# A two-layer convolution and mixture-of-experts kernel on one core: the last loop reordered, and the routing plan moved ahead of three package splits

## The chip, the cores and the metric

The kernel runs on 1 core of a Trainium2 chip. The metric is the device time of one execution, in microseconds. The core's engines are PE (TensorE, matrix products), DVE (VectorE), ACT (ScalarE), POOL (GpSimd) and SP (SyncE, which here only issues DMAs). Each runs its own instruction stream in order; between engines and DMAs there are semaphores. A DMA issue occupies the engine that issues it, and the instructions behind it on that engine wait.

## The reference

x has 64 x 32 x 512 numbers, cond 64 x 64. Everything is float32.

```
x = x + L0_ffn(L0_cond(x, cond))
x = x + L1_ffn(L1_cond(x, cond))

L0_cond, L1_cond: out = x
  for w, b, mw, mb, typ in 4 layers ('same', 'upsample', 'same', 'downsample'):
    s = style @ mw.T + mb                          # 64 samples x 32 channels
    weight = SCALE * w * s[:, None, :, None]       # an own 32 x 32 x 3 kernel per sample
    weight = weight * rsqrt(sum(weight^2, (2, 3)) + eps)
    out = conv1d(out, weight) + b                  # x2 up with blur, or /2 down with blur

L0_ffn: 16 experts, top 4, and a shared expert, for 2048 rows of 512
    scores = sigmoid(x @ gate_w.T) + bias
    topk_w, topk_idx = top_k(scores, 4);  topk_w /= sum(topk_w)
    out = sum over the 4 experts of  w_e * ((silu(x @ Wg_e.T) * (x @ Wu_e.T)) @ Wd_e.T)
    out = out + (silu(x @ Sg.T) * (x @ Su.T)) @ Sd.T

L1_ffn: a linear layer and 8 low-rank experts of rank 16, top 2
    out = x @ W_base.T + b_base
    route_w = top 2 of softmax(x @ W_gate.T), normed to a sum of 1
    out = out + 16 / 16 * sum over e of  ((x @ A_e.T) * route_w_e) @ B_e.T
```

## The kernel before

The 2048 rows are 16 groups (g) of 128 rows; a group holds four samples of 32 channels, and its row length is 512. The four convolutions of a layer are folded into one composite kernel per sample, built on the chip and used as block-diagonal matrices of 128 x 128, five steps and two column pairs each. A product of float32 numbers is three products of high and low halves in a faster number form (PARTS), so most operands exist twice: ACT makes the high half from a PSUM bank, DVE subtracts it and leaves the low half (`x_high`, `x_low`, `xt_high_of`, `xt_low_of`, `zt_high`, `zt_low`). PE needs both.

Each engine has one hand-written program, and the order of the calls in it is the order of the work. The stages, in order:

- **Convolution of layer 0**, the gate scores and the choice of 4 experts for each group.
- **Shared stage**: 16 tiles (one per group) in 8 pairs h go through the shared expert: transposition (xT), products with gate and up, silu and product (z), transposition (zT), product down, and `rows_and_x`, which adds x to the result on DVE (`ty`). ACT stores that sum (`save`) and loads the next x tile (`x_tile_of`). Beside it the routing plan is made on DVE: `last_place`, `plan_padding`, `plan_starts`, `plan_packages`, `plan_rows`, `plan_table`, one call behind each of the first six pairs (the list `between` of `tiles`). POOL scatters the rows to their experts' places by indirect DMAs, and splits the weights of each expert (a package) into high and low halves (`split_pack`), which are loaded by `load_pack`.
- **Expert stage**: 80 tiles of 128 sorted rows through their experts. In front of it stand `a3_high` and `a3_low`, a first step of layer 1's composite kernels.
- **Build**: layer 1's composite kernels for all 16 groups, on PE, ACT and DVE, in steps k = -2 to 7. In the same steps POOL gathers for each group the four expert rows of each token (`gather`, four indirect DMAs), and DVE adds them up (`combine`: four operations on 128 x 512), after which SP writes the sum to memory as the input of layer 1. BUILD_SUMS says which sums stand in which step: one in the first four, two in the later five, 14 in all. DVE keeps two gather buffers: the gather of g+2 waits for the sum of g.
- **Last loop**: turns i = 0 to 9. Turn i applies the convolution of layer 1 to groups 2i and 2i+1 (`apply`, 30 products each), and handles the linear and low-rank part of the groups before. DVE chooses the two low-rank experts in `largest`, `likeliest`, `weigh`, `rank_low`, and `result` adds PE's sums to the residual (`yo`). In turns 1, 3 and 5 (ENDS) the corrections at the ends of the rows are computed too, in four stages. SP loads the input of the convolution (`load_x1`) and writes each group's composite kernel into the block-diagonal matrix (`place_kernel`: 8 DMAs of 80 KB), loads the residual, and stores the result. There are two buffers of the matrix, one for even and one for odd groups, so a group's kernel is placed once the group two before has been applied (it waits for `conv_bank1`). POOL adds the bias to the residual (`add_bias`).

The order of PE in a turn before is: apply(2i), the low-rank products of the turn before, base products of 2i-2 and 2i-1 (the linear layer, 12 products of 512 columns each), apply(2i+1), the gate products. On DVE a turn begins with xt_low, then x_low of group 2i+2, then `result`.

## Time and profile before

| | us |
|---|---|
| median of 3 runs | 1068.74 |
| lowest and highest | 1064.27 and 1069.59 |
| the profiled execution, its own time | 1064.72 |
| its span in the trace | 1062.9 |
| PE busy (share of the span) | 910.1 (86%) |
| DVE busy | 480.5 (45%) |
| POOL busy | 440.5 (41%) |
| ACT busy | 351.8 (33%) |

The span has these stages, by the first instructions of each in the trace: convolution of layer 0 to 228, the shared stage to 343.8, the experts to 763, the build to 851, and the last loop to 1062.9. The shares above are means over stages that have different limits; each stage is read by itself. "PEclk" in a row is the granted clock of TensorE as a share of full speed. In a timeline a row merges neighbouring instructions of one form (x30), and the bracket at its end is the idle time of that engine just before and what ended it.

### The profile page before, as it was taken

Reading aid. Unit: us, or ns where it says so; the run is one execution under the profiler, and the core shown is the slowest. Engines: PE = TensorE matmul, PEld = TensorE weight load, DVE = VectorE, ACT = ScalarE, POOL = GpSimd, SP = SyncE. Lnnn points to the kernel's source line nnn. Section 1 sums busy time; section 2 is a strip of 40 time slices with the busy share of each in tenths; the row PEclk is TensorE's granted clock in tenths of the full one; section 3 lists DMA queues with packets and bytes.
Section 4 is the critical chain, followed back from the end, with each engine's and each line's share of the span. In section 5 each row is a group of like instructions: output and inputs, shape, how many; then the busy total and the mean of one; then the engine's idle time right before and its main releaser. Section 6 shows DMA issues by size and latency. Waiting matters only on the chain.

```text
span 1062.9 us, 17633 instructions
## 1 busy us (share of the span) xinstructions
PE 910.1 (86%) x5022; PEld 777.6 (73%) x5023; DVE 480.5 (45%) x1351; ACT 351.8 (33%) x927; POOL 440.5 (41%) x392
## 2 busy tenths in 40 slices
PE   5878888877896799999979999999887578688887
PEld 5778888865675677777757777777677577577776
DVE  6733345345565433233213233232378855444555
ACT  3344444331221233333323433433343122123321
POOL 4523244459684440449699930000077722000011
PEclk9989899868998899999989999999898669899999
DMA  6667698877895546548667434334389875545551
GB/s 160 168 174 180 194 284 256 262 241 242 275 323 151 139 101 176 158 102 238 184 179 224 143 107 110 99 115 128 105 239 304 276 220 141 138 125 145 139 149 68
DMA packets 125921, 190.39 MB, mean 179 GB/s; under 512 B 19760, under 2 KB 68912, under 8 KB 125488
## 3 DMA queue, kind: packets, MB, share of 16 engines
q1 hardware_dynamic: 78672, 85.27, 30.7%
q0 software_dynamic: 21216, 70.57, 22.0%
q10 hardware_dynamic: 25984, 33.96, 9.1%
q8 instruction: 24, 0.39, 0.2%
q14 instruction: 25, 0.20, 0.1%
HBM read 108.92 MB, written 59.83 MB: 159 GB/s over the span
## 4 chain that ended last, share of the span: by engine, by line
PE 54%; DVE 9%; DMA 5%; SPq 5%; POOL 3%; issue 2%; ACT 2%; ACTq 1%; DVEq 0%; POOLq 0%
PE bank L712 45%; SPq L402 4%; PE bank L1207 4%; DMA xrow<-x_rows 3%; DVE csum L1765 2%; PE bank L1225 2%; POOL pack L1927 1%; PE bank L722 1%; DVE A L661 1%; PE bank L832 1%; DMA gath<-tile_y,yslot 1%; POOL gath L2037 1%; DMA x_rows<-csum 1%; DMA csum<-token_y 1%; POOL pack L1924 1%
## 5 line engine op out<-in xcount | busy, mean ns | idle before, releaser
L712 PE MATMUL bank<-pack,xT 128*128 (+1 forms) x1344 | 374.5, 420 | 38.2 <-DVE yo L1833 18.1
L712 PEld LDWEIGHTS bank<-pack,xT 128*128 128x128 f32 x1344 | 249.6, 197 | 87.6 <-DVE yo L1833 18.9
L712 PE MATMUL bank<-pack,zT 128*128 (+1 forms) x576 | 155.8, 407 | 21.4 <-DVE zT L1698 21.4
L712 PE MATMUL bank<-xin,composite 128*128 128x256 f32 x960 | 137.8, 307 | 15.0 <-DMA composite<-kernels 14.8
L712 PEld LDWEIGHTS bank<-pack,zT 128*128 128x128 f32 x576 | 107.5, 192 | 54.1 <-DVE zT L1698 22.7
L1693 DVE TENSOR_TENSOR xT<-bank,xT 128x512 fp32r<-128x512 f32 x96 | 66.2, 691 | 178.3 <-ACT xT L972 178.1
L712 PEld LDWEIGHTS bank<-xin,composite 128*128 128x128 f32 x960 | 133.0, 218 | 18.0 <-DMA composite<-kernels 17.1
L722 PE MATMUL bank<-A,back_taps 128*128 128x224 f32 (+2 forms) x720 | 113.3, 316 | 27.4 <-DVE A L661 22.7
L722 PEld LDWEIGHTS bank<-A,back_taps 128*128 128x128 f32 x720 | 105.8, 209 | 31.0 <-DVE A L661 25.7
L1927 POOL TENSOR_TENSOR pack<-rawp,pack 128x1552 fp32r<-128x1552 f32 (+1 forms) x28 | 91.9, 3284 | 3.1
L1977 POOL DMA_INDIRECT sorted_x<-prow,slot x64 | 62.7, 980 | 72.0 <-DVE slot L1536 47.8
L2020 POOL TENSOR_TENSOR res<-res,bb 128x512 f32<-128x512 f32 x16 | 20.4, 1288 | 169.7 <-DMA res<-x_rows 169.7
L972 ACT ACTIVATE xT<-bank 128x512 fp32r<-128x512 f32 x96 | 57.0, 596 | 90.6 <-PE bank L1207 41.0
L2037 POOL DMA_INDIRECT gath<-tile_y,yslot x64 | 69.1, 1079 | 30.4 <-issue 17.2
L1703 DVE TENSOR_TENSOR z<-bank,sg 128x256 f32<-128x256 f32 x96 | 40.7, 424 | 89.3 <-ACT sg L982 89.3
L1924 POOL CAST pack<-rawp 128x1552 fp32r<-128x1552 f32 (+1 forms) x28 | 39.0, 1394 | 95.9 <-PE bank L712 55.1
L987 ACT ACTIVATE ty<-bank 128x512 f32<-128x512 f32 x80 | 47.8, 598 | 87.6 <-PE bank L712 87.6
L982 ACT ACTIVATE sg<-bank 128x256 f32<-128x256 f32 x96 | 37.0, 385 | 105.6 <-PE bank L712 105.6
L633 ACT ACTIVATE crow<-bank,out_scale 128x254 f32<-128x254 f32 x64 | 32.4, 558 | 108.0 <-PE bank L712 85.8
L695 DVE TENSOR_TENSOR xin<-xrow,xin 128x512 fp32r<-128x512 f32 x24 | 16.6, 692 | 103.0 <-ACT xin L610 103.0
L1698 DVE TENSOR_TENSOR zT<-bank,zT 128x256 fp32r<-128x256 f32 x96 | 40.3, 420 | 47.8 <-ACT zT L977 47.8
L1207 PE MATMUL bank<-con,tin 128*128 128x128 f32 x384 | 61.5, 285 | 0.0
(295 smaller groups left out, 1129.3 us busy)
## 6 DMA issues: line engine op xcount, KB each, us to landing
tin<-sorted_x SPq DMA_DIRECT2D x80, 256.0 KB, 3.1
tile_y<-ty ACTq DMA_DIRECT2D x80, 256.0 KB, 3.6
rawp<-in_packs POOLq DMA_DIRECT2D x53, 256.0 KB, 5.4
rawp<-in_packs POOLq DMA_DIRECT2D x12, 528.0 KB, 7.3
composite<-kernels SPq DMA_DIRECT2D x72, 80.0 KB
raw<-in_packs POOLq DMA_DIRECT2D x20, 256.0 KB, 5.8
composite<-kernels1a SPq DMA_DIRECT2D x64, 80.0 KB, 2.8
composite<-kernels1b SPq DMA_DIRECT2D x64, 80.0 KB, 2.1
```

Source lines behind the costliest of these rows:

```text
L402: eng.dma_start(kernel0[64 * q + C * b:64 * q + C * b + C, u, pair, :, b, :].bitcast(F), src[:, first:first + STEPS5 * 2 * PART2] .rearran ...
L712: mm = pe.matmul(dst, lhs(p), rhs(q), start=start and k == 0, stop=stop and k == n - 1)
L722: mm = pe.matmul(dst, lhs(p), rhs(q), start=k == 0, stop=k == n - 1, skip_group_check=True)
L972: act.activation(xT[:, u, 0, :, :].rearrange("p c t -> p (c t)"), bank[6 + u][:, :], ACT.Copy)\
L987: act.activation(ty[:, u, :], bank[4 + u][:, :], ACT.Copy).then_inc(s_ty, 1)
L1207: mm = pe.transpose(bank[6 + u][:, j * P:(j + 1) * P], tin[:, u, j * P:(j + 1) * P], ident)
L1693: tt(xT[:, u, 1, :, :].rearrange("p c t -> p (c t)"), bank[6 + u][:, :], xT[:, u, 0, :, :].rearrange("p c t -> p (c t)").bitcast(F), SUB). ...
L1703: tt(z[:, u, :], bank[u][:, I0:GU], sg[:, u, :], MUL).then_inc(s_tz, 1)
L1924: pool.tensor_copy(pack[:, place(m), 0, cols], raws[RAW[m]][:, cols]).then_inc(s_pk_hi, 1)
L1927: ins = pool.tensor_tensor(pack[:, place(m), 1, cols], raws[RAW[m]][:, cols], pack[:, place(m), 0, cols].bitcast(F), SUB)
L1977: pool.indirect_dma_start(out=xs, out_offset=bass.IndirectOffsetOnAxis(ap=slot[:, g, k:k + 1], axis=0), in_=prow[:, u, :], in_offset=None) ...
L2037: pool.indirect_dma_start(out=gath[:, u, k, :], out_offset=None, in_=ys, in_offset=bass.IndirectOffsetOnAxis(ap=yslot[:, g, k:k + 1], axis ...
```

## The change

It moves work; almost nothing is computed otherwise.

1. **Build and last loop.** Each build step has one sum (`combine(k + 1)`), so nine stand in the build, and the seven of groups 9 to 15 stand in turns 0 to 3 of the loop. `result` on DVE stands ahead of `x_low` of group 2i+2, which moves behind `likeliest`. The kernels of odd groups are placed from POOL instead of SP. PE's base products of 2i-1 move behind apply(2i+1). SP loads the convolution's input for turn i+2 at the end of turn i; before, it loaded that for turn i+1 at the start of turn i. On ACT the exponents stand ahead of x_high.
2. **Shared stage.** The plan's parts stand behind pairs 0 to 3 (one, one, two and two of them) instead of 0 to 5. On POOL the padding and the wait for the plan stand ahead of the splits of packages 1 to 3. `rows_and_x(h-1, 1)` stands behind the first xt_low of pair h+1, and `rows_and_x(h, 0)` behind the second; on ACT the saves and loads move with them. `last_ranks` and `total` write to columns of bank 3 instead of waiting for the sums with x.
3. `a3_high` and `a3_low` of layer 1 move from the start of the expert stage to its end.

The core of the diff:

```diff
-        BUILD_SUMS = {-1: (0,), 0: (1,), 1: (2,), 2: (3,), 3: (4, 5), 4: (6, 7), 5: (8, 9), 6: (10, 11), 7: (12, 13)}
-        EARLY_SUMS = 14
+        EARLY_SUMS = 9
-        SUMS = {0: (14,), 1: (15,)}
+        SUMS = {0: (9, 10), 1: (11, 12), 2: (13, 14), 3: (15,)}
...
@@ SP, last loop
             for i in range(NB + 2):
-                for u in range(2):
-                    if 2 * i + 2 + u < NG:
-                        load_x1(2 * i + 2 + u)
                 if i + 1 < NB:
                     place_kernel(sp, 1, 2 * i + 2)
...
                 for g in SUMS.get(i, ()):
                     summed(g)
-                if i + 1 < NB:
-                    place_kernel(sp, 1, 2 * i + 3)
+                for u in range(2):
+                    if 2 * i + 4 + u < NG:
+                        load_x1(2 * i + 4 + u)
...
@@ ACT, shared stage
+                for h in range(n):
+                    if h + 1 < n:
+                        xt_high(h + 1, 0)
+                    if h > 0:
+                        save(h - 1, 1, ytok, 2 * h - 1)
+                        x_tile_of(h, 1)
+                    zt_high(h, 0)
+                    silu(h, 1)
...
@@ PE, last loop
                 if i > 0:
+                    if i in ENDS:
+                        pe.wait_ge(s_xtl[1], 2 * i)
+                        ends_sums(pe, ENDS[i], 0)
                     low_rank(i - 1)
...
-                    base_products(2 * i - 1)
                     if i in ENDS:
                         ends_sums(pe, ENDS[i], 2)
                 if i < NB:
-                    apply(pe, 1, 2 * i + 1, (lambda: ends_sums(pe, ENDS[i], 3)) if i in ENDS else None)
+                    apply(pe, 1, 2 * i + 1)
+                if i in ENDS:
+                    ends_sums(pe, ENDS[i], 3)
+                if i > 0:
+                    base_products(2 * i - 1)
...
@@ DVE, shared stage
+                for h in range(n):
+                    if h + 1 < n:
+                        xt_low(h + 1, 0)
+                    if h > 0:
+                        rows_and_x(h - 1, 1)
+                    zt_low(h, 0)
+                    gated(h, 1)
...
-            tiles(0, NG // 2, last_choose,
-                  (lambda: last_place(LAST + 1), plan_padding, plan_starts, plan_packages, plan_rows, plan_table),
-                  rows_and_x)
+            shared_tiles({0: (lambda: last_place(3, (I0, I0 + E0)),), 1: (plan_padding,), 2: (plan_starts, plan_packages),
+                          3: (plan_rows, plan_table)})
+            tiles(NG // 2, TILES // 2, (plan_results, plan_results_rows))
             a3_low(dve, NB)
-            tiles(NG // 2, TILES // 2, None, (plan_results, plan_results_rows))
...
@@ DVE, build and last loop
-                for g in BUILD_SUMS.get(k, ()):
-                    combine(g)
+                if k >= -1:
+                    combine(k + 1)
...
-                if i + 1 < NB:
-                    x_low(dve, 1, 2 * i + 2)
                 if i > 1:
                     for u in range(2):
                         late1(i - 2)[4](u)
...
                     likeliest()
-                    if i in ENDS:
-                        ends_evict(dve, link, ENDS[i], 2)
+                if i + 1 < NB:
+                    x_low(dve, 1, 2 * i + 2)
...
+                for n, g in enumerate(SUMS.get(i, ())):
+                    combine(g)
...
@@ POOL, shared stage
-            for m in range(EARLY_PACKS, 3):
-                split_pack(m)
-                load_pack((2, 5, 3)[m])
             scatters(NB - 1)
...
-            split_pack(3)
-            load_pack(6)
             pool.wait_ge(s_route, 1)
+            for m in range(EARLY_PACKS, 4):
+                split_pack(m)
+                load_pack((2, 5, 3, 6)[m])
...
@@ POOL, build and last loop
-            for g in range(NG - 1):
+            for g in range(EARLY_SUMS + 2):
                 gather(g)
-            for g in range(2):
-                add_bias(g)
-            gather(NG - 1)
-            for g in range(2, NG):
-                add_bias(g)
+                if g == 3:
+                    place_kernel(pool, 1, 1)
+            for i in range(NB + 1):
+                for g in SUMS.get(i, ()):
+                    if g + 2 < NG:
+                        gather(g + 2)
+                if i > 0:
+                    for u in range(2):
+                        add_bias(2 * i - 2 + u)
+                if 2 * i + 3 < NG:
+                    place_kernel(pool, 1, 2 * i + 3)
```

What this makes of the engines' orders is shown at three places. A row is a line of the kernel, the operation, and in brackets the semaphores waited for.

**SP and POOL in the last loop.** On SP before, in turn 2: the kernel of an odd group ends one turn, then come the convolution's input for the next two groups (`xrow<-x_rows`), and the kernel of the next even group.

```order
L402 DMA composite<-kernels1a 32x5x128 [waits conv_bank1,a0_ready]
L402 DMA composite<-kernels1a 32x5x128 x7
L419 DMA xrow<-x_rows 64x2x512 [waits x_low1,x1_saved2]
L419 DMA xrow<-x_rows 64x2x511
L419 DMA xrow_b<-x_rows 64x2x512 [waits x_low1,x1_saved3]
L419 DMA xrow_b<-x_rows 64x2x511
L402 DMA composite<-kernels1a 32x5x128 [waits conv_bank1,a0_ready]
L402 DMA composite<-kernels1a 32x5x128 x7
L513 DMA res<-x_rows 128x512 [waits out_rows,x1_saved2]
L513 DMA res<-x_rows 128x512 [waits out_rows,x1_saved3]
```

On SP after, in the same turn, one kernel is left, with the residuals, the results and the sums between it and the inputs:

```order
L401 DMA composite<-kernels1a 32x5x128 [waits conv_bank1,a0_ready]
L401 DMA composite<-kernels1a 32x5x128 x7
L512 DMA res<-x_rows 128x512 [waits out_rows,x1_saved2]
L512 DMA res<-x_rows 128x512 [waits out_rows,x1_saved3]
L516 DMA out<-yo 128x512 [waits out_rows] x2
L501 DMA x_rows<-csum 128x512 [waits combined] x2
L418 DMA xrow<-x_rows 64x2x512 [waits x_low1,x1_saved0]
L418 DMA xrow<-x_rows 64x2x511
L418 DMA xrow_b<-x_rows 64x2x512 [waits x_low1,x1_saved1]
L418 DMA xrow_b<-x_rows 64x2x511
```

On POOL after, in turns 0 to 2, the odd kernels stand behind gathers and the bias; before, POOL had no `composite` row there:

```order
L2074 DMA gath<-tile_y,yslot 128x512 [waits combined] x36
L401 DMA composite<-kernels1a 32x5x128 [waits conv_bank1,a0_ready]
L401 DMA composite<-kernels1a 32x5x128 x7
L2074 DMA gath<-tile_y,yslot 128x512 [waits combined] x8
L2057 TENSOR_TENSOR res<-res,bb 128x512 [waits residual_in0]
L2057 TENSOR_TENSOR res<-res,bb 128x512 [waits residual_in1]
L401 DMA composite<-kernels1a 32x5x128 [waits conv_bank1,a0_ready]
L401 DMA composite<-kernels1a 32x5x128 x7
L2074 DMA gath<-tile_y,yslot 128x512 [waits combined] x4
L2057 TENSOR_TENSOR res<-res,bb 128x512 [waits residual_in0]
L2057 TENSOR_TENSOR res<-res,bb 128x512 [waits residual_in1]
L401 DMA composite<-kernels1a 32x5x128 [waits conv_bank1,a0_ready]
```

The eight odd kernels have left SP's queue and joined POOL's; the inputs went behind the stores.

**DVE in the last loop.** Before, in a turn's first half, `xin<-xrow,xin` (x_low of the next even group) stands ahead of the two `yo`:

```order
L701 TENSOR_TENSOR xT<-bank,xT 128x2x128 [waits xt_high1]
L701 TENSOR_TENSOR xT<-bank,xT 128x2x128
L695 TENSOR_TENSOR xin<-xrow,xin 128x2x256 [waits x_high1]
L1833 TENSOR_TENSOR yo<-bank,res 128x512 [waits residual_and_bias,out_saved0,layer1_sums]
L1833 TENSOR_TENSOR yo<-bank,res 128x512 [waits residual_and_bias,out_saved1,layer1_sums]
```

After, it stands behind the choice of the experts:

```order
L701 TENSOR_TENSOR xT<-bank,xT 128x2x128
L1867 TENSOR_TENSOR yo<-bank,res 128x512 [waits residual_and_bias,out_saved0,layer1_sums]
L1867 TENSOR_TENSOR yo<-bank,res 128x512 [waits residual_and_bias,out_saved1,layer1_sums]
L1819 COPY low<-bank 128x136 [waits gate_sums1]
...
L1840 TENSOR_TENSOR lg<-lg 128x2 [waits low_rank_steps]
L1841 MAX_INDEX i8b<-lg 128x8 x2
L695 TENSOR_TENSOR xin<-xrow,xin 128x2x256 [waits x_high1,low_rank_steps]
```

The two `yo`, which free the banks of PE's base products, no longer stand behind an operation that waits for SP's load.

**ACT in the shared stage.** Before, in a pair of tiles, the first transposed z follows the transposed x directly, and a save stands behind the second x:

```order
L972 ACTIVATE xT<-bank 128x512 [waits tile_xt]
L976 ISA
L977 ACTIVATE zT<-bank 128x256 [waits tile_zt]
L981 REGISTER_ALU
L982 ACTIVATE sg<-bank 128x256 [waits tile_up]
```

After, a save and a load stand between them:

```order
L970 ACTIVATE xT<-bank 128x512 [waits tile_xt]
L993 DMA token_y<-ty 128x512 [waits tile_y]
L997 DMA x_tile_72<-in_x 128x512
L975 ACTIVATE zT<-bank 128x256 [waits tile_zt]
L980 ACTIVATE sg<-bank 128x256 [waits tile_up]
```

So zT of pair h's first tile now waits, on ACT, for the sum with x of the tile before (`tile_y`).

## Rows read from the trace of the kernel before

**Rows 1.** Windows of build and last loop, core 0.

```profile
core 0: us, PE busy (x) PEld busy (x) DVE busy (x) ACT busy (x) POOL busy (x), PEclk, DMA share, GB/s
763.00:851.00 88.00, 62.61 (x402) 60.59 (x400) 70.74 (x162) 27.45 (x67) 60.28 (x64) 0.83 0.85 266
869.00:1063.00 194.00, 159.01 (x980) 140.82 (x980) 97.21 (x373) 50.56 (x188) 24.16 (x20) 0.91 0.48 129
```

**Rows 2.** Chain of waits in turn 2: start us, us, what.

```profile
901.17 0.59 SPq L402
...
906.38 0.62 SPq L419
...
907.04 4.15 DMA xrow<-x_rows
...
912.51 0.69 DVE yo L1833
...
913.25 2.07 PE bank L712 x4
```

**Rows 3.** Windows of turns 2 to 6, columns as in rows 1.

```profile
897.20:927.40 30.20, 20.33 (x119) 17.70 (x118) 14.14 (x42) 7.22 (x27) 2.53 (x2) 0.83 0.48 128
927.40:955.50 28.10, 23.85 (x159) 21.57 (x158) 13.27 (x61) 7.18 (x27) 2.51 (x2) 0.94 0.48 123
955.50:978.40 22.90, 19.17 (x119) 17.04 (x118) 10.99 (x37) 7.16 (x27) 2.53 (x2) 0.93 0.55 149
978.40:1004.10 25.70, 22.58 (x159) 20.32 (x158) 14.55 (x61) 7.18 (x27) 2.59 (x2) 1.00 0.52 134
1004.10:1027.20 23.10, 19.45 (x121) 17.34 (x120) 11.06 (x37) 7.43 (x28) 2.58 (x2) 0.93 0.57 149
```

**Rows 4.** PE's timeline in turn 7: start us, us, engine, line, operation.

```profile
1026.96 3.86 PE L712 MATMUL bank<-xin,composite 128*128 128x256 f32 x30
...
1045.21 0.66 PE L782 MATMUL bank<-con,crow 128*128 128x128 f32 x4 [1.33 <-ACT crow L641]
```

**Rows 5.** DVE's timeline in the build.

```profile
797.48 0.94 DVE L661 SCALAR_TENSOR_TENSOR kernels1a<-bank,mod_s,kernels1a 128x288 fp32r<-128x288 f32 x2
...
810.86 3.12 DVE L1765 SCALAR_TENSOR_TENSOR csum<-gath,wnow,csum 128x512 f32<-128x512 f32 x4 [2.19 <-DMA csum<-token_y]
...
834.02 3.11 DVE L1765 SCALAR_TENSOR_TENSOR csum<-gath,wnow,csum 128x512 f32<-128x512 f32 x4 [2.70 <-DMA gath<-tile_y,yslot]
...
848.66 0.94 DVE L661 SCALAR_TENSOR_TENSOR kernels1b<-bank,mod_s,kernels1b 128x288 fp32r<-128x288 f32 x2
```

**Rows 6.** POOL's timeline in the shared stage, DMA issues.

```profile
246.21 2.46 POOL L1918 DMA_DIRECT2D raw<-in_packs  x4
...
296.11 2.10 POOL L2001 DMA_INDIRECT sorted_x<-zero,padi  x1 [0.30 <-issue]
```

**Rows 7.** Line L402's DMA issues: ns min/median/max, first and last start.

```profile
L402 SPq DMA_DIRECT2D composite<-kernels1a x64: 590/605/1899, 785.0 to 930.9; - x64
```

**Rows 8.** The page's DMA issues: count, KB each, median us to landing.

```profile
composite<-kernels1a SPq DMA_DIRECT2D x64, 80.0 KB, 2.8
```

**Rows 9.** PE's groups from 236 to 343.8: busy us, mean ns, idle before.

```profile
L712 PE MATMUL bank<-pack,zT 128*128 128x512 f32 x96 | 29.4, 448 | 19.5 <-DVE zT L1698 19.5
```

**Rows 10.** PE's timeline in the shared stage and at its end.

```profile
260.96 2.93 PE L712 MATMUL bank<-pack,zT 128*128 128x512 f32 x6 [6.40 <-DVE zT L1698]
...
351.70 4.66 PE L712 MATMUL bank<-pack,xT 128*128 x12 [6.91 <-DVE xT L1693]
```

**Rows 11.** DVE's timeline in the shared stage and at its end.

```profile
295.30 0.69 DVE L1709 TENSOR_TENSOR ty<-bank,x_tile 128x512 f32<-128x512 f32 x1 [0.56 <-PE bank L712]
...
322.60 3.41 DVE L1668 CAST tab<-tabf 1x240 int32<-1x240 f32 x1
...
346.04 4.85 DVE L661 SCALAR_TENSOR_TENSOR A<-k,scl,A 128x192 fp32r<-128x192 f32 x2 [1.39 <-ACT A L569]
```

**Rows 12.** ACT's timeline around 297.

```profile
297.51 0.60 ACT L972 ACTIVATE xT<-bank 128x512 fp32r<-128x512 f32 x1 [3.24 <-issue]
```

112 lines of the change are left out of this document (65 added, 47 removed).

## The prediction

> **What bounds the kernel now.** I read the page's shares first: PE is busy 86% of the span, so the question is where PE waits. Then the windows by stage. In the build DVE is busy 70.74 of 88.00 us and PE 62.61: DVE sets the pace there. In the last loop PE is busy 159.01 of 194.00 at a clock of 0.91, DVE 97.21, POOL only 24.16 [rows 1]: no engine is full, so something is late in each turn. The chain of waits names it, in turn 2: eight issues of a kernel's placement on SP from 901.17, the input's two issues behind them, the input's landing 4.15 us after 907.04, then x_low, and only then the sums yo at 912.51, which free the banks for PE's base products at 913.25 [rows 2]. PE is released by an addition that doesn't need the input at all; it merely stands behind x_low in DVE's order. Last I read the turns one by one. They take 28.1 and 25.7 us with the corrections of the row ends, 30.2, 22.9 and 23.1 without [rows 3]. The last turn that applies the convolution has nothing late but a wait of 1.33: from 1026.96 to the last product of its second apply, 1045.21 + 0.4, it takes 18.65 [rows 4]; less the 1.33 that is 17.3 at full clock. I take 17.3 as what a plain turn costs PE by itself.
>
> **The build.** A sum's four operations take 3.12 us on DVE; with two small ones around them I count 3.5. Between the last pieces of kernel 5 at 797.48 and those of kernel 15 at 848.66 are five steps, 51.2 us [rows 5]. In four of them a second sum goes: 14.0. With it go two waits of a second sum for its gather or its loaded row, 2.19 and 2.70 [rows 5], since the gather then has a whole step, (51.2 - 18.9) / 5 = 6.5 us. 14.0 + 4.9 = 18.9, so the loop starts 19 us earlier. The sums aren't gone; they are priced in the loop below. One odd placement joins POOL here behind a gather: it is covered, since POOL's gather (four issues; 60.28 us for 64 instructions [rows 1] are some 4 for four) may take two steps, 13, with its landing; without that cover it costs its 4.9 of issue (priced below).
>
> **The last loop, turns 0 and 1.** Their 46 us (from 851 [rows 1] to 897.2 [rows 3]) have two and two sums now, instead of one and one. DVE is busy 13 to 15 us of 26 to 30 in turns with a row end or a sum's rest [rows 3], so 3.5 more fits beside PE, but not everywhere: an estimate of 5 us gained, mostly from turn 1's yo.
>
> **Turns 2 to 6.** A turn with row ends is a plain one plus 40 more PE instructions: by turn 5 (22.58 us busy at clock 1.00) against turn 6 (19.45 at 0.93) that is 22.58 - 19.45 x 0.93 = 4.5 [rows 3], so 21.8. Turn 2 keeps a wait: its odd kernel stands on POOL behind the sum of group 12, the gather of 14 (4 us), the bias (2.53 [rows 3]) and its own issue (8 x 0.6 = 4.9); counted from DVE's order that lands around 888, while PE wants it around 883: 4.8 us, and with the clock that a waiting PE loses, 22.9 in all. So: turn 2 30.2 to 22.9, -7.3; turn 3 28.1 to 21.8, -6.3; turn 4 22.9 to 17.4, -5.5; turn 5 25.7 to 21.8, -3.9; turn 6 23.1 to 17.5, -5.6. Sum -28.6. The turn after them and the tail lose one wait of this kind, -2; what follows the last products stays. What is late next in a plain turn is PE itself; ACT (7.2) and DVE (11) lie beside it [rows 3]. The chance that something small stands in a turn that I can't see I price at 4 us back.
>
> 19 + 5 + 28.6 + 2 - 4 = 50.6.
>
> **The odd placements on POOL.** The trace shows no plain DMA of this kind on POOL, so I bound its issue. Below: four loads of packages took 2.46, 0.6 each, and SP's median for the same placement is 605 ns. Above: one indirect issue beside DVE's plan took 2.10 [rows 6], and SP's longest was 1.9 [rows 7]. POOL's could not be faster than nothing, and being faster than 0.6 gains nothing, because PE doesn't wait for POOL in a plain turn. I take 0.6, the nearest in kind. In a plain turn a placement may start when the odd apply ends and must have landed at the next odd apply: 18.65 - 3.86 = 14.8 us of cover [rows 4]; 4.9 of issue and 2.8 to land [rows 8] fit in that twice.
>
> The Trainium skill, "SBUF — State Buffer", section "SBUF: two separate sides", speaks against this edit: a DMA issued from POOL has its descriptors written by GpSimd, and while DVE holds the port they share, that writing stops; it gives some 620 ns alone and 3100 ns beside DVE copies. By that figure, as an estimate, a placement would take 25 us and the kernel would be slower. The trace agrees with it in direction only: 2.10 against 0.6 is the worst here.
>
> **The shared stage.** PE's waits before zT products are 19.5 us in the stage [rows 9], the largest 6.40 [rows 10]. I see the plan behind them, and its operations stretched: a cast of 240 numbers on one partition takes 3.41 [rows 11], as long as four sums of 128 x 512 [rows 5], while POOL splits a package. With the splits behind the plan these waits go; the last pair's stays, and two short waits for bank space go in its place: -19.3. Against it stands the new order on ACT: zT waits for the sum with x of the tile before. After the sum (295.30 + 0.69) the next activation began at 297.51 [rows 11, 12]: 1.5 us for the store's and the load's issue, where before nothing stood. So some 1.6 us in each of pairs 1 to 6, 9.6; and where the plan's parts now come by one or two pairs together, they delay the sums themselves by an estimated 0.3, 2.1, 3.3 and 2.5, 8.2. 19.3 - 9.6 - 8.2 = 1.5 gained. Bounds: -9.7 if the plan's parts cost nothing, +3 if they collide with POOL's padding and scatters instead.
>
> **The step before the experts.** a3_low takes 4.85 us on DVE ahead of the first tiles [rows 11] and PE waits 6.91 there [rows 10]. It moves to the end of the expert stage, where DVE has nothing else: -5 (from -4.5 to -6.6). The plan arrives some 30 us earlier and the splits some 10 later; the first is no gain, and the second is covered, since the last of them ends well before the experts start.
>
> **Sum.** -50.6 - 1.5 - 5 = -57.1, against the profiled execution's 1064.72: 1007.6. Its runs lie from 1064.27 to 1069.59, median 1068.74, so the profiled one is at the fast end; I put 2 us on it: **1010**.
>
> **The rivals.** (A) POOL's issue is held by DVE, at 1.7 us a DMA rather than 0.6. What speaks for it is the 2.10 beside DVE's work, against it the 0.6 of the package loads. A placement is then 13.6: the first one delays a gather by some 6.5, that of turn 2 is later by 8.7, and in five plain turns 13.6 + 2.8 - 14.8 = 1.6 us shows, 8. With 23 on the sum: 1033. (B) The five sums moved into the loop stay on the path: turns 1 to 3 become DVE's. For it: DVE would have 14 + 3.5 us and its operations wait in a chain with PE and ACT; against it: 14 of 28 is half. 5 x 3.5 = 17.5: 1027. (C) The loop's turns don't shrink, since another thing is as late as the input: for it, each turn has a wait for crow from ACT [rows 4] and the choice of experts is a long chain; against it, the chain of waits names the input in turn 2. Then the build gains 19, the loop pays 17.5 for its sums, and the other stages give 6.5: 1057. (D) Slower than before: the same mechanism as in A, but far beyond the worst row. At 2.8 us a DMA a placement is 22.4, and with its landing 10.4 over the cover of 14.8, in seven turns 73: 1083. It decides from about 2.5 us a DMA on, where the seven excesses eat the 57. The largest issue in the trace is 2.10. (E) No change: the gains of the build return in the loop and the loop's in its tail; no row speaks for it: 1066.
>
> The Trainium skill's "DMA: Bandwidth & Descriptors", section "Issuing engines are not separate DMA queues", says that issuing from several engines saves only the sequencer's time, which is usually small beside the transfer. Here it is not small: 8 issues of 0.605 are 4.9 us against 2.8 to land [rows 7, 8]. By the rule the edit on SP's queue would be worth little; that is a part of C.
>
> **Chances.** The forecast 0.60, A 0.15, B 0.12, C 0.06, D 0.04, E 0.03. What a measurement of this kernel can tell from no change is about 0.5%, 5 us. Faster: 0.60 + 0.15 + 0.12 + 0.06 = 0.93; the same 0.03; slower 0.04. Range: below, the 4 us for unseen waits come back, the shared stage gains 8 more, turn 2's wait goes (4), the step before the experts gives 1.5: 17.5, so 992. Above, A and B are in it, with a little over A's 1033: 1037.
>
> **What would show it.** In the profile after: the loop's first apply 19 us earlier, less the shift of 6 us before it; plain turns of 17 to 18 us, with PE's clock near 1.0; a turn 2 that still waits for the odd kernel; POOL's composite issues of 0.6 us each (A and D: 1.7 and more); DVE's yo right behind xt_low, and no wait of PE for yo; in the shared stage no DVE plan operation above 3 us but PE waits of 1.6 in front of zT, released by ACT behind a store; the first expert tile's products without the 6.91. The forecast is wrong if turns of 23 us are left, or if PE's waits in the loop end with a placement from POOL in every turn.

## The result and the profile after

The changed kernel takes 1019.67 us (median of 4 runs, 1018.02 to 1023.28), the kernel before 1066.8 (median of 4): a ratio of 0.9562, 95% interval 0.9523 to 0.9602. The forecast was 1010, with a range of 992 to 1037. The profiled execution has a span of 1017.0 and took 1018.9, against 1062.9 and 1064.72: 45.9 us less in the span, where the sum of the forecast's terms was 57.1.

I cut both spans at the same PE instructions: the first products of the shared stage, of the experts, of the build (A with back_taps), and the first apply of the loop and of each turn. A turn therefore contains PE's waits up to the next turn's first apply.

| stage | before | after | measured | forecast |
|---|---|---|---|---|
| convolution of layer 0 | 233.9 | 235.6 | +1.7 | 0 |
| shared stage, to the experts' first products | 117.8 | 104.7 | -13.1 | -6.5 |
| experts | 411.2 | 411.3 | +0.1 | 0 |
| build | 88.1 | 70.5 | -17.6 | -19 |
| turns 0 and 1 | 46.3 | 54.3 | +8.0 | -5 |
| turn 2 | 30.2 | 26.6 | -3.6 | -7.3 |
| turn 3 | 28.1 | 23.9 | -4.2 | -6.3 |
| turns 4, 5, 6 | 22.9, 25.7, 22.8 | 17.2, 21.7, 17.2 | -5.7, -4.0, -5.6 | -5.5, -3.9, -5.6 |
| from turn 7 to the end | 35.9 | 34.1 | -1.8 | -2 |

The turns that answer to [rows 3] are now bound by PE alone. Windows of turns 4 to 6 after (columns as in rows 1):

```profile
926.87:944.06 17.19, 17.19 (x119) 15.82 (x118) 10.81 (x37) 7.27 (x27) 3.69 (x4) 1.00 0.70 194
944.06:965.72 21.66, 21.66 (x159) 20.28 (x158) 14.31 (x62) 7.28 (x27) 10.09 (x17) 1.00 0.72 180
965.72:982.92 17.20, 17.20 (x120) 15.83 (x118) 10.20 (x38) 7.31 (x27) 4.40 (x6) 1.00 0.54 146
```

PE is busy for the whole of each, and its clock is at its upper level throughout, where it was at 0.93 in the two plain turns before. There PE waited for yo, and the clock stood at 0.77 over the products behind that wait and at 1.00 over the rest of the turn. PE's row and two windows of turn 4 before:

```profile
965.02 7.39 PE L712 MATMUL bank<-pack,xT 128*128 128x512 f32 x24 [2.40 <-DVE yo L1833]
```

```profile
955.51:965.02 9.51, 7.11 (x55) 6.70 (x54) 3.76 (x10) 4.19 (x15) 0.00 (x0) 1.00 0.77 189
965.02:972.30 7.28, 7.28 (x25) 5.80 (x26) 6.15 (x24) 0.68 (x4) 2.53 (x2) 0.77 0.63 199
```

In turns 0 to 2 after, two waits are new, those for an odd kernel, and one is longer, that for crow. PE's timeline, the rows with these waits:

```profile
842.20 1.12 PE L780 MATMUL bank<-con,crow 128*128 128x128 f32 x4 [10.72 <-ACT crow L641]
...
865.14 6.49 PE L712 MATMUL bank<-xin,composite 128*128 128x256 f32 x30 [6.87 <-DMA composite<-kernels1a]
...
893.13 6.20 PE L712 MATMUL bank<-xin,composite 128*128 128x256 f32 x30 [6.62 <-DMA composite<-kernels1a]
```

The chain of waits through turns 0 and 1 says why (start, us, what):

```profile
828.57 0.58 SPq L418
...
829.20 10.47 DMA xrow<-x_rows
839.70 0.67 ACT xin L610
...
841.20 0.76 DVE csum L1799
...
853.24 4.03 POOL composite L401 x7
857.27 7.83 DMA composite<-kernels1a
...
865.14 6.49 PE bank L712 x30
```

SP issues the convolution's input of group 2 only behind the ninth sum, at 828.57, which is 6.5 us after the loop's first products at 822.09. That alone is not new: before, the same load was issued at 858.98, 8.0 us after the first products at 850.95. What is new is its landing, 10.47 us instead of 5.42. In x_at_start, zt_first, loop_only and pe_order below, which have this order of the loads, it took 7.8 to 9.1. The kernel before, its chain and PE's wait for the same crow:

```profile
858.98 0.62 SPq L419
...
859.64 5.42 DMA xrow<-x_rows
```

```profile
867.58 1.12 PE L782 MATMUL bank<-con,crow 128*128 128x128 f32 x4 [4.30 <-ACT crow L641]
```

Two engines stand behind this load. ACT has x_high of group 2 ahead of the rows of group 1, so PE waits 10.72 for crow, where it waited 4.30. DVE has x_low of group 2 ahead of the sums of groups 9 and 10, so the sums start 12 us late, the gathers that wait for these sums too, and the odd kernel, which stands behind the gathers on POOL, lands at 865.1. Of that, the last of its eight DMAs takes 7.83 us to land, where the prediction counted 2.8 [rows 8]; with 2.8, PE's wait of 6.87 would be some 2 (an estimate from these rows). DVE's row for the first of it:

```profile
840.39 0.69 DVE L695 TENSOR_TENSOR xin<-xrow,xin 128x512 fp32r<-128x512 f32 x1 [12.46 <-ACT xin L610]
```

In the shared stage, the cast of 240 numbers that took 3.41 [rows 11] has this row in DVE's timeline after:

```profile
297.43 0.27 DVE L1686 CAST tab<-tabf 1x240 int32<-1x240 f32 x1
```

And PE's waits there, answering to [rows 9, 10]: no more 6.40, but one in every pair.

```profile
256.29 1.65 PE L712 MATMUL bank<-pack,zT 128*128 128x512 f32 x6 [1.59 <-DVE zT L1716]
269.26 1.96 PE L712 MATMUL bank<-pack,zT 128*128 128x512 f32 x6 [2.88 <-DVE zT L1716]
284.80 2.93 PE L712 MATMUL bank<-pack,zT 128*128 128x512 f32 x6 [4.05 <-DVE zT L1716]
300.86 2.72 PE L712 MATMUL bank<-pack,zT 128*128 128x512 f32 x6 [3.35 <-DVE zT L1716]
313.18 1.65 PE L712 MATMUL bank<-pack,zT 128*128 128x512 f32 x6 [0.81 <-DVE zT L1716]
323.88 1.65 PE L712 MATMUL bank<-pack,zT 128*128 128x512 f32 x6 [0.80 <-DVE zT L1716]
335.89 1.65 PE L712 MATMUL bank<-pack,zT 128*128 128x512 f32 x6 [0.93 <-DVE zT L1716]
340.26 3.07 PE L712 MATMUL bank<-pack,xT 128*128 x12 [1.84 <-DVE xT L1711]
```

### The profile page after: what moved, and what is told of

Its sections match the earlier page's. It is cut to its first block, busy times and chain, and to the rows that moved or that the text cites. A ratio compares the mean times of both kernels' runs of the same rounds, so it can differ in the third digit from the quotient of the medians.

```text
span 1017.0 us, 17518 instructions
## 1 busy us (share of the span) xinstructions
PE 893.1 (88%) x5022; PEld 767.9 (76%) x5023; DVE 464.2 (46%) x1351; ACT 352.4 (35%) x927; POOL 476.7 (47%) x456
## 4 chain that ended last, share of the span: by engine, by line
PE 57%; DVE 9%; POOL 5%; DMA 4%; issue 3%; ACT 1%; ACTq 1%; SPq 0%; POOLq 0%; DVEq 0%
PE bank L712 46%; PE bank L1221 4%; DVE csum L1799 3%; PE bank L1239 2%; POOL gath L2074 2%; POOL pack L1966 1%; DMA composite<-kernels1a 1%; PE bank L722 1%; PE bank L730 1%; DMA gath<-tile_y,yslot 1%; DMA xrow<-x_rows 1%; PE bank L830 1%; POOL composite L401 1%; DVE A L661 1%; POOL pack L1963 1%
## 5 line engine op out<-in xcount | busy, mean ns | idle before, releaser
L712 PE MATMUL bank<-pack,xT 128*128 (+1 forms) x1344 | 366.5, 413 | 15.0 <-POOL pack L1966 8.6
L712 PEld LDWEIGHTS bank<-pack,xT 128*128 128x128 f32 x1344 | 243.0, 193 | 61.0 <-issue 12.1
L712 PE MATMUL bank<-pack,zT 128*128 (+1 forms) x576 | 153.7, 403 | 18.1 <-DVE zT L1716 18.0
L712 PE MATMUL bank<-xin,composite 128*128 128x256 f32 x960 | 137.4, 307 | 26.9 <-DMA composite<-kernels1a 13.5
L712 PEld LDWEIGHTS bank<-pack,zT 128*128 128x128 f32 x576 | 106.6, 190 | 50.2 <-DVE zT L1716 17.2
L722 PEld LDWEIGHTS bank<-A,back_taps 128*128 128x128 f32 x720 | 103.4, 205 | 29.4 <-DVE A L661 25.3
L2016 POOL DMA_INDIRECT sorted_x<-prow,slot x64 | 62.5, 977 | 75.9 <-DVE slot L1554 47.8
L975 ACT ACTIVATE zT<-bank 128x256 fp32r<-128x256 f32 x96 | 36.8, 384 | 89.3 <-PE bank L1239 63.2
```

The costliest lines, as they stand in the source:

```text
L712: mm = pe.matmul(dst, lhs(p), rhs(q), start=start and k == 0, stop=stop and k == n - 1)
L722: mm = pe.matmul(dst, lhs(p), rhs(q), start=k == 0, stop=k == n - 1, skip_group_check=True)
L2016: pool.indirect_dma_start(out=xs, out_offset=bass.IndirectOffsetOnAxis(ap=slot[:, g, k:k + 1], axis=0), in_=prow[:, u, :], in_offset=None) ...
```

## The experiments

Each edit is made to the changed kernel, except where said. Each run has 4 or 5 timed executions beside the kernel before on the same chip; ratios are to it. Stage lengths are cut as in the table above, from one profiled execution each. They vary: where the order of build and loop is that of the changed kernel, the loop took 194.9 (the changed kernel), 192.5 (x_at_start), 190.5 (zt_first) and 191.1 (loop_only), and the build 70.5 to 75.9. Most of this lies in turns 0 and 1. So a loop that is 4 us shorter than 194.9 shows nothing by itself. Turns 4 to 6 agree to 0.1 in these four.

**x_early: the input of groups 2 and 3 loaded earlier.**

```diff
                 if g == 0:
                     place_kernel(sp, 1, 0)
-            for g in range(2, 4):
-                load_x1(g)
+                if g > 5 and g < 8:
+                    load_x1(g - 4)
```

> Only SP's order in the build: the convolution's input of groups 2 and 3 is loaded behind sums 6 and 7 instead of behind sum 8. Theory 1 (the input of group 2 is loaded too late, and all of turn 0 hangs on it: DVE's idle 12.46 us before x_low, PE's 10.72 before the crow products, sums 9 and 10, hence the gathers and the odd kernel of turn 1): the 10.72 goes to under 2, turn 0 from 20.9 to about 11, the wait for the odd kernel in turn 1 shrinks from 6.87 to about 4: 12 us faster than the changed kernel, near 1007. Theory 2 (the DMA queues are full at that time, and a load of 10.5 us is long wherever it is issued): it collides with the gathers of the build instead, DVE waits for gathers there, and less than 4 us are gained.

1009.92 us, ratio 0.9479 (0.941 to 0.9548). The loop is 185.8 instead of 194.9, 9.1 less. Turns 0 and 1 take 16.4 and 26.0. The wait for crow falls from 10.72 to 1.55, and the next thing is late, the even kernel, which SP can place only once the first apply has ended:

```profile
831.86 0.65 PE L780 MATMUL bank<-con,crow 128*128 128x128 f32 x4 [1.55 <-ACT crow L641]
838.76 6.26 PE L712 MATMUL bank<-xin,composite 128*128 128x256 f32 x30 [6.24 <-DMA composite<-kernels1a]
854.78 5.24 PE L712 MATMUL bank<-xin,composite 128*128 128x256 f32 x30 [1.81 <-DMA composite<-kernels1a]
...
882.66 6.47 PE L712 MATMUL bank<-xin,composite 128*128 128x256 f32 x30 [7.39 <-DMA composite<-kernels1a]
```

The build isn't longer for it (71.4, within its spread), so nothing is lost to the gathers there. The load still takes 8.9 us to land, but PE does not wait for it. Theory 1 holds for the cause, with 9 where it said 12 and a turn 0 of 16.4 where it said 11; the wait for the odd kernel of turn 2 stays (7.39).

**odd_first: the odd kernel ahead of the gathers.**

```diff
             for i in range(NB + 1):
+                if i > 0:
+                    for u in range(2):
+                        add_bias(2 * i - 2 + u)
+                if 2 * i + 3 < NG:
+                    place_kernel(pool, 1, 2 * i + 3)
                 for g in SUMS.get(i, ()):
                     if g + 2 < NG:
                         gather(g + 2)
-                if i > 0:
-                    for u in range(2):
-                        add_bias(2 * i - 2 + u)
-                if 2 * i + 3 < NG:
-                    place_kernel(pool, 1, 2 * i + 3)
```

> Only POOL's order in the last loop: in each turn the bias, then the odd kernel's placement, then the gathers (the changed kernel: gathers, bias, placement). Theory 1 (the odd kernel is late because it stands behind gathers that wait for sums): PE's waits of 6.87 and 6.62 for composite go, about 12 us faster than the changed kernel, near 1007; PE's 10.72 of turn 0 stays. Theory 2 (its landing of 7.8 us in full queues is what makes it late): the wait moves but stays at 5 or more, and under 4 us are gained. The gathers, now behind the wait for the odd apply, can hold sums in turns 2 and 3: up to 4 us lost.

1011.56 us, ratio 0.9487 (0.9422 to 0.9552). The loop is 187.6, 7.3 less, between the numbers of the two theories. Both waits for odd kernels are gone. In their place an even kernel is waited for at the start of turn 1 (3.88), and turn 3 grows from 23.9 to 28.1, with waits for DVE's hwT (2.23) and edges_p (2.99). The expectation put such a loss on the gathers behind the placement; but odd_on_sp below, where gathers stand first on POOL, has the same turn 3 (29.3), so that cause isn't shown.

**both: the two together.**

> Both edits: input of groups 2 and 3 earlier, and the odd kernel ahead of the gathers. Theory 1: turn 0 near 11 us, no wait for composite over 2 us, about 20 us faster than the changed kernel, near 1000. Theory 2: under 8 us.

1008.81 us, ratio 0.9456 (0.9387 to 0.9524): 11 us faster than the changed kernel, where theory 1 said 20, and by the medians no different from x_early alone. The loop is 180.3, 14.6 less than 194.9 and some 12 less than the mean of the four loops above. In the span 3 of it are lost again: the convolution of layer 0, which the edits don't touch, ended at 238.6 in this execution instead of 235.6. In turns 0 to 3 PE still waits for even kernels (4.41 and 2.17) and for DVE's edges_p (2.79 and 3.38); DVE is busy 68.21 of their 88.70 us.

**odd_on_sp: the odd kernels placed from SP again.**

```diff
-                if g == 0:
-                    place_kernel(sp, 1, 0)
+                if g < 2:
+                    place_kernel(sp, 1, g)
...
                     summed(g)
+                if 2 * i + 3 < NG:
+                    place_kernel(sp, 1, 2 * i + 3)
...
@@ POOL
-                if g == 3:
-                    place_kernel(pool, 1, 1)
...
-                if 2 * i + 3 < NG:
-                    place_kernel(pool, 1, 2 * i + 3)
```

> All odd kernels are placed from SP again, at the turn's end as before the change, ahead of the next inputs; the rest as changed. If moving them to POOL carries the gain of the plain turns: SP has some 17 us of issues in a turn of 17.3 and the inputs wait behind a kernel that waits for the odd apply, so plain turns (turn 4: 17.2) grow to 20 or more, 15 to 20 us slower than the changed kernel, near 1036. If the order of DVE's sums yo carries it: the plain turns stay within 1 us, and since the odd kernels of turns 0 to 2 no longer stand behind gathers, it is 5 to 10 us faster.

1016.1 us, ratio 0.9541 (0.947 to 0.9612), not clearly apart from the changed kernel; the loop is 187.5, 7.4 shorter than the changed kernel's, and turns 0 to 3 take 95.9 instead of 104.8. Turns 4 to 6 take 18.7, 21.7 and 17.2, and PE waits for nothing in them. The 1.5 more in turn 4 is the clock, at 0.67 over its first apply, behind a wait of 2.76 for edges_p at the end of turn 3:

```profile
921.24 1.09 PE L782 MATMUL bank<-con,crow 128*128 128x128 f32 x8 [2.76 <-DVE edges_p L876]
```

```profile
922.09:927.30 5.21, 5.21 (x34) 5.21 (x33) 1.64 (x5) 1.06 (x4) 0.00 (x0) 0.67 0.61 145
```

odd_first and both, with the odd kernels on POOL, have the same turn 4 (18.6 and 18.7). So the second answer came, with 4 us where it said 5 to 10: with the sums yo ahead of x_low, moving the odd kernels off SP's queue is worth nothing that these rows show in turns 4 to 6.

**yo_behind_x: the order of DVE and ACT as before.**

```diff
@@ ACT
-                if i > 0:
-                    exponents(i - 1)
                 if i + 1 < NB:
                     x_high(act, 1, 2 * i + 2)
+                if i > 0:
+                    exponents(i - 1)
@@ DVE
+                if i + 1 < NB:
+                    x_low(dve, 1, 2 * i + 2)
                 if i > 1:
                     for u in range(2):
                         late1(i - 2)[4](u)
...
                     likeliest()
-                if i + 1 < NB:
-                    x_low(dve, 1, 2 * i + 2)
```

> Only the order of DVE and ACT in the last loop is as before the change: x_low of the next even group ahead of the sums yo, and x_high ahead of the exponents; SP loads the inputs a turn early, as changed. Theory 1 (what carries the plain turns is that the input is loaded a turn earlier, so that x_low isn't late wherever it stands): turns 4 and 6 stay at 17 to 18 us, under 4 us slower than the changed kernel. Theory 2 (the swap of yo and x_low carries it, as the prediction's chain has it): the plain turns go back to 22 or 23 and the kernel is 20 to 30 us slower, near 1045.

1030.56 us, ratio 0.9666 (0.9622 to 0.9711): 11 us slower than the changed kernel. The loop is 203.7, 8.8 longer. In turn 2 the chain of [rows 2] is back whole: the input of group 6 lands at 889.13, x_high, x_low and yo follow, and PE waits 8.24, where it waited 8.43 in the kernel before.

```profile
891.19 4.51 PE L712 MATMUL bank<-pack,xT 128*128 128x512 f32 x12 [8.24 <-DVE yo L1867]
```

The turn is only 0.5 longer for it (27.1 against 26.6), since the wait for the odd kernel lies inside this one. Turns 4 to 6 take 18.2, 24.5 and 18.1, 4.7 more in sum. PE again waits for yo in turns 4 and 6, but only 0.77 instead of 2.40 and 2.32. DVE's timeline in turn 4 shows the old chain, with another link at its end:

```profile
936.85 0.69 DVE L695 TENSOR_TENSOR xin<-xrow,xin 128x512 fp32r<-128x512 f32 x1 [4.56 <-ACT xin L610]
937.46 1.28 DVE L1867 TENSOR_TENSOR yo<-bank,res 128x512 f32<-128x512 f32 x2
```

x_low waits for ACT's x_high, and that stands behind the rows of crow, not behind a load. Neither theory's number came: undone by itself, the swap gives back a third of what turns 4 to 6 gained.

**x_at_start: the loads at the start of a turn.**

```diff
-            for g in range(2, 4):
-                load_x1(g)
             for i in range(NB + 2):
+                for u in range(2):
+                    if 2 * i + 2 + u < NG:
+                        load_x1(2 * i + 2 + u)
...
-                for u in range(2):
-                    if 2 * i + 4 + u < NG:
-                        load_x1(2 * i + 4 + u)
```

> Only SP's order: the inputs of the next turn are loaded at the start of a turn, ahead of the even kernel's placement, as before the change; DVE's yo stays ahead of x_low. Theory 1 (the earlier load carries it): x_low is late, it now stands behind likeliest and holds the rest of the choice of the experts, and the plain turns go to 20 us or more, 10 to 25 us slower than the changed kernel. Theory 2 (the swap carries it): plain turns of 17 to 18 us, within 4 us.

1017.45 us, ratio 0.9526 (0.9481 to 0.957). The expectation was mistaken about the edit: with nothing between them, the end of turn i and the start of turn i+1 are one place, and the order of each engine's instructions is that of the changed kernel row for row. The change's description, that the inputs are loaded a turn earlier, was mistaken in the same way. What brought the inputs forward in SP's queue was the odd placement that went from between them. So the run tests nothing of the loads; it is a repeat of the changed kernel on another chip, 2.2 us away.

**yo_and_x_back: the two edits before, together.** For the same reason its order is that of yo_behind_x.

> Both edits of the two runs before undone together: x_low ahead of the sums yo (with x_high ahead of the exponents), and SP's input loads at the start of the turn. Each alone left the plain turns at 17.2 and 18.2 us. If each of the two covers for the other: turns 4 and 6 go back to 22 us or more, the kernel is 20 us or more slower than the changed one, near 1042. If something else carries the plain turns (PE's base products of 2i-1 behind the second apply, or the odd kernels off SP's queue): they stay below 20.

1031.36 us, ratio 0.9686 (0.963 to 0.9743), 0.8 us from its twin; turns 4 to 6 take 18.1, 22.9 and 18.2. It says how well a run repeats, and nothing on the cover that I meant to test. The true counterpart, the swap undone with the odd kernels on SP, wasn't tried.

**pe_order: PE's order as before.**

```diff
                         ends_sums(pe, ENDS[i], 2)
+                    base_products(2 * i - 1)
                 if i < NB:
                     apply(pe, 1, 2 * i + 1)
                 if i in ENDS:
                     ends_sums(pe, ENDS[i], 3)
-                if i > 0:
-                    base_products(2 * i - 1)
```

> Only PE's order: the base products of 2i-1 stand ahead of the second apply again. If the cover that this apply gives to the wait for yo is needed: turns 4 and 6 go from 17.2 to 19 us or more, 8 us or more slower. If yo is early anyway by DVE's order: within 3 us.

1027.85 us, ratio 0.9638 (0.9596 to 0.9679): 8 us slower, as the first answer had it, but not for its reason. Turns 4 to 6 take 20.0, 23.7 and 20.2, 7.9 more. In these turns it isn't yo that is waited for. PE's rows at the ends of turns 3, 4 and 5:

```profile
924.78 1.44 PE L780 MATMUL bank<-con,crow 128*128 128x128 f32 x8 [2.08 <-DVE edges_p L874]
...
945.49 0.66 PE L780 MATMUL bank<-con,crow 128*128 128x128 f32 x4 [1.33 <-ACT crow L641]
...
968.73 1.09 PE L780 MATMUL bank<-con,crow 128*128 128x128 f32 x8 [1.85 <-DVE edges_p L874]
```

The rows of crow follow the second apply on ACT. With twelve base products (2.97 us) between them and the next use, PE finds them ready; without, it waits the 1.33 of [rows 4] in each plain turn. The rest of a plain turn's loss, 1.5 to 1.7 us, is the clock at its start. Windows of turn 4, its first apply and what follows:

```profile
925.86:931.00 5.14, 5.14 (x33) 5.14 (x32) 1.51 (x4) 0.93 (x3) 0.95 (x2) 0.71 1.03 253
931.00:945.90 14.90, 13.56 (x87) 12.00 (x86) 8.76 (x30) 5.40 (x20) 2.52 (x2) 1.00 0.56 154
```

The clock fell behind the wait of 2.08 for edges_p at the end of turn 3, which directly followed the narrow products of the row ends (24 columns). In the changed kernel the same wait, 2.00 at 926.02, has twelve base products ahead of it, and turn 4 starts at 1.00. Behind the wait of 1.33 the clock stayed at 1.00, in turn 5 here (945.90 to 969.58). Turn 7 of the kernel before has that wait too, and a clock of 1.00:

```profile
1026.96:1045.61 18.65, 17.32 (x119) 15.83 (x117) 9.90 (x37) 6.50 (x28) 2.58 (x2) 1.00 0.30 85
```

**sums_early: 14 sums in the build, as before.**

```diff
-        EARLY_SUMS = 9
+        BUILD_SUMS = {-1: (0,), 0: (1,), 1: (2,), 2: (3,), 3: (4, 5), 4: (6, 7), 5: (8, 9), 6: (10, 11), 7: (12, 13)}
+        EARLY_SUMS = 14
...
-        SUMS = {0: (9, 10), 1: (11, 12), 2: (13, 14), 3: (15,)}
+        SUMS = {0: (14,), 1: (15,)}
...
-            for g in range(EARLY_SUMS + 2):
+            for g in range(NG):
                 gather(g)
...
-                if k >= -1:
-                    combine(k + 1)
+                for g in BUILD_SUMS.get(k, ()):
+                    combine(g)
```

> Sums and gathers as before the change: 14 sums in the build, two in its later steps, and groups 14 and 15 in turns 0 and 1; the rest as changed. By the prediction's term the build is 18 us longer. If the loop's first turns were bound by the five moved sums (rival B), they give all of it back, and the time stays within 4 us of the changed kernel. If the sums lie beside PE and turns 0 to 3 are held by the late input and the odd kernels behind the gathers: those waits of 6.9 and 6.6 go too, since no gather stands in the loop, the loop is some 10 us shorter and the kernel 8 us slower, near 1027.

1027.13 us, ratio 0.9613 (0.9577 to 0.9649). The build is 90.4, 19.9 longer; the loop is 182.6, 12.3 shorter, and its turns 0 to 3 take 25.7, 25.7, 18.4 and 21.7. The last answer came, and nearly to its number. In part that is a coincidence: the waits for odd kernels in turns 1 and 2 (6.87 + 6.62) are gone, and so is the 2.00 for edges_p in turn 3, but turn 0 is 4.8 longer, with PE waiting 11.21 for crow and 4.17 for an even kernel. So PE waits for the late input with or without the five sums in the loop.

**loop_only: the changes of build and loop on the kernel before.**

> The kernel before with the changes of build and last loop alone; the shared stage, the plan, the package splits and the a3 steps are as before. By the traces the span from the shared stage's first products to the experts' is 13.1 us longer in the kernel before (117.8 against 104.7), and the rest doesn't depend on it: 1033, 13 us slower than the changed kernel. The prediction's terms would have it 6.5 us slower. If the gain of the stage were lost again at a later wait, it would be within 3.

1027.98 us, ratio 0.964 (0.9593 to 0.9687), 8 us slower than the changed kernel by the medians, where 13 was expected. Its shared stage takes 119.0, 14.4 more than the changed kernel's. The rest of the program gave a part back: in this execution the convolution of layer 0 was 3.1 shorter and the loop 3.8. PE's waits of the kernel before are there:

```profile
275.25 2.93 PE L712 MATMUL bank<-pack,zT 128*128 128x512 f32 x6 [6.33 <-DVE zT L1700]
...
351.58 4.58 PE L712 MATMUL bank<-pack,xT 128*128 x12 [6.39 <-DVE xT L1695]
```

**zt_first: ACT's store behind zT in the shared stage.**

```diff
+                    zt_high(h, 0)
                     if h > 0:
                         save(h - 1, 1, ytok, 2 * h - 1)
                         x_tile_of(h, 1)
-                    zt_high(h, 0)
```

> Only ACT's order in the shared stage: the transposed z of a pair's first tile stands ahead of the store and the load of the tile before. If the store and the load on ACT hold zT (the prediction's 1.6 us a pair; the trace shows waits of 0.8 to 4.05 there): the waits before zT products in pairs 1 to 6, 13.5 us in sum, fall by 5 to 9, and the kernel is 5 us faster. If it is DVE that is late (the sum with x and the plan's parts in front of zt_low): the waits stay within 2 us in sum, no difference.

1007.08 us, ratio 0.9459 (0.9403 to 0.9515): 12.6 us faster by the medians, where 5 was expected. The shared stage takes 92.0, 12.6 less. PE's waits in pairs 1 to 6 fall from 13.5 to 5.9, three waits now:

```profile
264.49 1.65 PE L712 MATMUL bank<-pack,zT 128*128 128x512 f32 x6 [1.43 <-DVE zT L1716]
276.79 1.66 PE L712 MATMUL bank<-pack,zT 128*128 128x512 f32 x6 [2.38 <-DVE zT L1716]
288.76 2.40 PE L712 MATMUL bank<-pack,zT 128*128 128x512 f32 x6 [2.06 <-DVE zT L1716]
```

The other 5 us are PE's own time: it is busy 88.44 us at a mean clock of 0.92 in the stage of the changed kernel, and 83.37 at 0.96 here, for the same products. (Before, it was 89.70 at 0.89.) The windows of the stage, the changed kernel's and then this one's (columns as in rows 1):

```profile
235.60:340.30 104.70, 88.44 (x397) 70.10 (x397) 48.25 (x120) 22.10 (x49) 71.43 (x63) 0.92 0.78 249
```

```profile
234.20:326.20 92.00, 83.37 (x396) 66.83 (x396) 48.34 (x120) 22.77 (x49) 63.72 (x59) 0.96 0.87 283
```

**best: x_early, odd_first and zt_first together.**

> Three edits together: inputs of groups 2 and 3 behind sums 6 and 7, the odd kernel ahead of the gathers, and ACT's store and load in the shared stage behind zT. If they add up: the loop is 14.6 us shorter than the changed kernel's and the shared stage 12.6, 992 us. If the shorter stage only makes the expert stage wait for its packages: 1005.

995.9 us (994.36 to 999.29), ratio 0.9336 (0.9299 to 0.9373), below the changed kernel's runs as a whole. The shared stage takes 93.5, the loop 179.8. The sum of the stages' gains, 992, came to within 4 us: the experts take 412.4, so the earlier start doesn't wait for packages.

## Why the prediction was right, and where not

The sign, the range and the bound (DVE in the build, one late thing per turn in the loop) were right; the gain was 11 us smaller than the sum. That it came so close is in part luck: turns 0 and 1 missed by 13 us and turns 2 and 3 by 5.8, and the shared stage gave 6.6 more than its term.

- **The build**: -17.6 against -19, and 19.9 when the sums are put back. The chain of DVE steps was read rightly.
- **Turns 4 to 6 and the tail**: within 0.2 us each. 17.3 us for a plain turn, read from the one turn in which nothing but the 1.33 was late, was 17.2. That turn's clock was 1.00, so that only the wait itself had to be taken off.
- **What carries the plain turns**: in turn 4 before, PE waited 2.40 for yo and 1.33 for crow, and was busy 19.18 instead of 17.20 for the same products, at a clock of 0.77 behind the wait for yo. So the wait that the prediction named was the larger part of the 5.7, and the 1.33, which it took off as a second thing, the smaller. Which edit removes the wait for yo is not settled. Undone one at a time, PE's order gives back 7.9 of the 15.4 us of turns 4 to 6, none of it a wait for yo; the swap on DVE and ACT gives back 4.7, with waits for yo of 0.77; with the odd placements back on SP PE doesn't wait for yo at all. So the swap and the shorter queue of SP can each stand in for most of the other, and prices that come from single edits don't add up to the whole. In turn 2 the swap alone removes the wait for yo, as yo_behind_x shows (8.24).
- **Turns 0 and 1, the step that failed**: "an estimate of 5 us gained" was +8.0. I worked out what the sums cost DVE, and not what stands behind them in the queues nor how long the DMAs there take to land. The input of group 2 landed in 10.47 us instead of 5.42, and PE waited 10.72 for crow instead of 4.30; the odd kernel of turn 1 stood behind eight gathers on POOL and landed in 7.83, and PE waited 6.87 for it. x_early and odd_first show that issuing these two earlier takes the waits away. The loop with both is 14.6 us shorter than the changed kernel's, some 12 against the mean of four.
- **Turn 2**: the forecast had its wait for the odd kernel, 4.8, for the reason that odd_first confirms; it was 6.62, with a landing of 5.3 instead of 2.8. The same wait in turn 1 it did not see, though the order on POOL showed both. Turn 3 missed by 2.1, with a wait of 2.00 for edges_p.
- **The shared stage**: -8.0 against -1.5 (the whole -13.1 less the 5.1 by which the wait at the experts' start fell, 6.91 to 1.84; the forecast of 5 for that was right). The cast of 3.41, which stood beside POOL's split, takes 0.27 ahead of the first split, as forecast; no run separates this cause from the others of the stage. The loss by ACT's new order was larger than its term, 12.6 by zt_first against 9.6, since PE's busy time fell too. Without that loss the stage would have gained 20.6, where the other two terms give 19.3 - 8.2 = 11.1. In zt_first PE's waits in the stage are 14.4 shorter than before, so the 8.2 for the plan's parts was some 3 too much; and the 6.3 us less that PE was busy there, from 89.70 before to 83.37, stood in no term.
- **The 4 us for unseen waits** had the right sign, and were about a quarter of what was needed.

Rival A is refuted for this kernel: POOL's placement of eight DMAs takes 4.64 us, 0.58 each, and with that D too. POOL's timeline in turn 1:

```profile
853.24 4.64 POOL L401 DMA_DIRECT2D composite<-kernels1a  x8
```

The eight odd placements took 4.54 to 4.76 us each to issue, SP's 5.16 and more. The Trainium skill's "SBUF — State Buffer", section "SBUF: two separate sides", which the prediction set against this edit, gives its 3100 ns beside DVE copies in a 2-port mode. Beside the eight odd placements DVE ran short operations, 0.75 us or less but for one, and most of them with two tensor inputs, so these runs don't test that figure. What made the two odd kernels late was their place in POOL's order and their landing, not their issue.

Rival B (the sums bind the loop) is refuted as the cause of the changed kernel's turns: with all seven sums still in the loop, an earlier load and another order of POOL bring it to 180.3 (both), and with two sums left in it it takes 182.6 (sums_early). With the waits for the odd kernels removed, DVE's edges_p, which stands behind sums there, is among the next waits (2.79 and 3.38). C is refuted by turns 4 to 6, and E by the time.

What stays open: why the kernel before and the same order repeated differ by some 5 us from execution to execution (1059.76 to 1070.5 in one series), the convolution of layer 0 taking 232.5 to 239.6; why the input and the odd kernels took longer to land in turns 0 to 2; and how long the plain turns are with the swap undone and the odd kernels on SP, which was not run.

## What to carry to other kernels

Before an instruction is moved to another engine, list what stands in front of it there and what each of these waits for: the issue cost 0.58 us as hoped, and PE then waited 6.87 for a placement that stood behind gathers. Take the time to land from a row with the same traffic beside it: 2.8 us became 5.3 and 7.83. When work moves from one stage to the next, ask which first loads of that stage can be issued earlier. Products that need nothing new are worth most where PE would wait, since a wait can cost clock beyond its own length. And when two edits are tested by undoing them one at a time, each may stand in for the other: undo them together as well.

## What the runs showed of the hardware that I had not expected

- To issue a DMA of this kind took POOL 0.58 us, no more than SP (0.605), with DVE busy 66.84 of the 104.80 us of turns 0 to 3.
- DMAs landed much later in turns 0 to 2 after than in the same places before: the input of group 2 in 10.47 us against 5.42, the last DMA of an odd kernel in 7.83 and 5.3 against 2.1 to 2.2 in turns 1 and 2 before. The window of turns 0 to 3 moved 218 GB/s after and 155 before. What made them late is not separated.
- A wait of PE cost its own length in some places and more in others. Behind 2.40 for yo the clock was at 0.77 (before), behind 2.08 and 1.85 for edges_p in pe_order at 0.71 and 0.69 over the next apply; behind 1.33 for crow, and behind the changed kernel's 2.00 with twelve base products ahead of it, it stayed at 1.00.
